# A two-layer language tower: the third normalization moved into the recurrent steps

### What is the reference?

```python
h = tok(x)                                       # embeddings
h = h + conv(layernorm(h))                       # state-space convolution
h = h + recurrent_experts(layernorm(h))          # 8 LSTM experts, top 2 of a router
h = h + attention(layernorm(h))                  # 8 heads of 64, then w_out and b_out
h = h + gated_experts(layernorm(h))              # 8 GELU experts, top 2

def layernorm(x, eps=1e-5):
    m, v = mean(x), var(x)
    return (x - m) / sqrt(v + eps)

# recurrent_experts: 8 steps, each over one sequence (512 tokens side by side),
# for both choices k and all experts e, with x masked to the tokens whose k-th choice is e:
gates = xt @ Wi + h @ Wh + b
i_, f_, g_, o_ = split(gates, 4)
c = sigmoid(f_) * c + sigmoid(i_) * tanh(g_)
h = sigmoid(o_) * tanh(c)
y = h @ Wo + bo                                  # times the router's share, summed over k and e
```

### What was edited?

- `norm3` as a stage of its own is gone. The last addition to sequence s in step s is its bias. In the units of step s + 1 follow its statistics (with expert 2), root (3), centering (4), high part (5), low part (6) and turn by TensorE (7), which is put into `XT[:, s]`, read no more by then. The last sequence is done behind the last unit, within the stage.
- Attention's weights are loaded and split in steps 1 and 2 of the recurrent stage.
- The expert weights are loaded from the start of `norm2` into a buffer of their own, and split in the routing stage: ScalarE's high parts of experts 0 and 1 ahead of its exponential and of the others behind `rows16`, VectorE's low parts at its end.
- The router's record holds the two one-hot sets (for the masks) and the summed shares (for the bias), turned separately. The bias is one fp32 product per step, behind the step's last output product, and is added without a weight.
- There are 5 mask buffers in place of 6.

```diff
+        for e in range(EXPERTS):
+            for name, at, width in (("Wi", 0, GD), ("Wh", GD, GD), ("Wo", 2 * GD, D)):
+                sp.dma_start(self.raw[:, e, at:at + width], self.d[name][e * P:(e + 1) * P, :]).then_inc(self.experts_in[e], 16)
         sp.wait_ge(self.later_in, 32)
+
+    def expert_high(self, act, e):
+        act.wait_ge(self.experts_in[e], 48)
+        for at, scale in ((0, WI_SCALE), (GD, WH_SCALE)):
+            self.nc.scalar.activation(self.wp[:, e, HI, at:at + GD], self.raw[:, e, at:at + GD], ACT.Copy, scale=scale)
+        self.nc.scalar.activation(self.wo[:, e, HI, :], self.raw[:, e, 2 * GD:], ACT.Copy, scale=WO_SCALE).then_inc(self.experts_hi, 1)
+
+    def expert_low(self, dve, e):
+        dve.wait_ge(self.experts_hi, e + 1)
+        for at, scale in ((0, WI_SCALE), (GD, WH_SCALE)):
+            self.nc.vector.scalar_tensor_tensor(self.wp[:, e, LO, at:at + GD], self.raw[:, e, at:at + GD], scale,
+                                                self.wp[:, e, HI, at:at + GD], ALU.mult, ALU.subtract)
+        self.nc.vector.scalar_tensor_tensor(self.wo[:, e, LO, :], self.raw[:, e, 2 * GD:], WO_SCALE, self.wo[:, e, HI, :],
+                                            ALU.mult, ALU.subtract)
...
-        bias_rows = m.sbuf("bias_rows", [P, 2, CHUNKS * D])
-        record = m.sbuf("record", [P, TILES, COLS])
+        record = m.sbuf("record", [P, 2, TILES, COLS])
...
-            sp.wait_ge(cleared, 1)
-            for t in range(CHUNKS):
-                for k in range(2):
-                    here = COLS * t + EXPERTS * k
-                    sp.dma_start(bias_rows[here:here + EXPERTS, k, t * D:(t + 1) * D], d["bo"]).then_inc(bias_in, 16)
+            load_bias_blocks(sp, bias_blocks, d["bo"], cleared, bias_in)
...
+            for n in range(2):
+                gate.expert_high(act, n)
             act.wait_ge(gap_ready, 1)
             A.activation(e[:, :], e[:, :], ACT.Exp).then_inc(exp_ready, 1)
-            act.wait_ge(bias_in, 32 * CHUNKS)
-            A.activation(bias_blocks[:, :, :], bias_rows[:, :, :], ACT.Copy, scale=OUT_SCALE)
             act.wait_ge(rows_psum, 1)
-            A.activation(rows16[:, :, :], psR[:, :, :], ACT.Copy).then_inc(rows16_ready, 1)
-            A.activation(rows[:, :, :], psR[:, :, :], ACT.Copy)
+            A.activation(rows16[:, :, :], psR[:, 0, :, :], ACT.Copy).then_inc(rows16_ready, 1)
+            for n in range(2, EXPERTS):
+                gate.expert_high(act, n)
+            act.wait_ge(rows_psum, 2)
+            A.activation(rows[:, :, :], psR[:, 1, :, :], ACT.Copy)
...
-            pe.wait_ge(record_ready, 1)
-            for b in range(SEQS):
-                last = nc.tensor.transpose(psR[:, b, :], record[:, b * CHUNKS:(b + 1) * CHUNKS, :].rearrange("p c j -> p (c j)"), ident[:, :])
-            last.then_inc(rows_psum, 1)
+            for n in range(2):
+                pe.wait_ge(record_ready, n + 1)
+                for b in range(SEQS):
+                    last = nc.tensor.transpose(psR[:, n, b, :], record[:, n, b * CHUNKS:(b + 1) * CHUNKS, :].rearrange("p c j -> p (c j)"),
+                                               ident[:, :])
+                last.then_inc(rows_psum, 1)
...
-            V.memset(bias_rows[:, :, :], 0.0).then_inc(cleared, 1)
-            own(V.memset(record[:, :, 2 * EXPERTS:], 0.0))
+            V.memset(bias_blocks[:, :], 0.0).then_inc(cleared, 1)
+            own(V.memset(record[:, 0, :, 2 * EXPERTS:], 0.0))
+            own(V.memset(record[:, 1, :, EXPERTS:], 0.0))
...
-            own(V.tensor_scalar(weights[:, 0, :], r1[:, :], 1.0 / OUT_SCALE, None, ALU.mult))
-            own.link(V.tensor_scalar(weights[:, 1, :], e[:, :], 1.0 / OUT_SCALE, None, ALU.mult))
             wide = lambda x: x.rearrange("p (t a) -> p t a", a=1).broadcast_to([P, TILES, EXPERTS])
-            own(V.tensor_tensor(logits[:, :, :], first[:, :, :], wide(weights[:, 0, :]), ALU.mult))
-            own.link(V.tensor_tensor(shares[:, :, :], second[:, :, :], wide(weights[:, 1, :]), ALU.mult))
-            V.tensor_tensor(shares[:, :, :], shares[:, :, :], logits[:, :, :], ALU.add)
+            own(V.tensor_tensor(first[:, :, :], first[:, :, :], wide(r1[:, :]), ALU.mult))
+            own.link(V.tensor_tensor(second[:, :, :], second[:, :, :], wide(e[:, :]), ALU.mult))
+            own.link(V.tensor_tensor(record[:, 1, :, 0:EXPERTS], first[:, :, :], second[:, :, :], ALU.add))
+            V.tensor_scalar(shares[:, :, :], record[:, 1, :, 0:EXPERTS], 1.0 / OUT_SCALE, None, ALU.mult).then_inc(record_ready, 1)
+            for n in range(EXPERTS):
+                gate.expert_low(dve, n)
...
-    BANKS, MASKS = 3, 6
+    BANKS, MASKS = 3, 5
...
+        STATS_AT, STD_AT, CENTER_AT, HI_AT, LO_AT, TURN_AT = 2, 3, 4, 5, 6, 7
+        outputs = []
+        for u in range(UNITS):
+            outputs.append(("unit", u))
+            if expert_of(u) == EXPERTS - 1:
+                outputs.append(("bias", step_of(u)))
+            if expert_of(u) == TURN_AT - 2 and step_of(u) >= 1:
+                outputs.append(("turn", step_of(u) - 1))
+        outputs.append(("turn", STEPS - 1))
+        output_index = {output: o for o, output in enumerate(outputs)}
+        added_until = lambda o: sum(kind != "turn" for kind, n in outputs[:o + 1])
+        normalized_in = lambda u, at: step_of(u) - 1 if step_of(u) >= 1 and expert_of(u) == at else None
...
+            def load_attention_weights(n):
+                if n >= 2:
+                    sp.wait_ge(att_lo, n - 1)
+                if n < 3:
+                    sp.dma_start(att_raw[:, n % 2, :], d[("w_q", "w_k", "w_v")[n]]).then_inc(att_in[n], 16)
+                else:
+                    sp.dma_start(att_raw[:, n % 2, :].rearrange("p (c d) -> p c d", d=D),
+                                 d["w_out"].rearrange("(c p) d -> p c d", p=P)).then_inc(att_in[n], 16)
...
-            load_masks(0)
-            load_weights(0)
-            load_weights(1)
-            for u in range(1, UNITS):
+            for u in range(UNITS):
                 load_masks(u)
-                if u + 1 < EXPERTS:
-                    load_weights(u + 1)
+                if EXPERTS <= u < 3 * EXPERTS and u % 4 == 0:
+                    load_attention_weights((u - EXPERTS) // 4)
...
             def output_bias(s):
-                for k in range(2):
-                    o = bias_output(s, k)
-                    if o >= 2:
-                        pe.wait_ge(out_added, o - 1)
-                    T.matmul(psY[:, o % 2, :], rows[:, s, :], bias_blocks[:, k, :], start=True, stop=True).then_inc(out_psum, 1)
+                o = output_index["bias", s]
+                free_bank(o)
+                T.matmul(psY[:, o % 2, :], rows[:, s, :], bias_blocks[:, :], start=True, stop=True).then_inc(out_psum, 1)
...
+                if e == EXPERTS - 1:
+                    output_bias(step_of(u))
+
+            def turn_normalized(s):
+                o = output_index["turn", s]
+                pe.wait_ge(norm_lo, s + 1)
+                free_bank(o)
+                for part in range(PARTS):
+                    for c in range(CHUNKS):
+                        last = T.transpose(psY[:, o % 2, :].bitcast(F16)[:, (part * CHUNKS + c) * P:(part * CHUNKS + c + 1) * P],
+                                           parts[:, part, c * D:(c + 1) * D], ident16[:, :])
+                last.then_inc(out_psum, 1)
...
-                    if u < EXPERTS:
-                        pe.wait_ge(weights_ready, u + 1)
-                    else:
+                    if u >= EXPERTS:
                         pe.wait_ge(hidden_lo, u - EXPERTS + 1)
                     pe.wait_ge(xm_ready, u + 1)
                     for g in order(u)[:2]:
                         gate(u, g)
                 if u >= 2:
                     output_product(u - 2)
+                if u < UNITS and normalized_in(u, TURN_AT) is not None:
+                    turn_normalized(normalized_in(u, TURN_AT))
                 if u < UNITS:
                     for g in order(u)[2:]:
                         gate(u, g)
-                    if u >= EXPERTS and expert_of(u) == 1:
-                        output_bias(step_of(u))
+            turn_normalized(STEPS - 1)
...
-            def split_high(e):
-                act.wait_ge(weights_in[e % 2], 48 * (e // 2 + 1))
-                for at, scale in ((0, WI_SCALE), (GD, WH_SCALE)):
-                    A.activation(wp[:, e, HI, at:at + GD], raw[:, e % 2, at:at + GD], ACT.Copy, scale=scale)
-                A.activation(wo[:, e, HI, :], raw[:, e % 2, 2 * GD:], ACT.Copy, scale=WO_SCALE).then_inc(hi_weights, 1)
...
+            def attention_weights_high(n):
+                act.wait_ge(att_in[n], 16)
+                here = slice(n * INNER, (n + 1) * INNER)
+                A.activation(att_wp[:, HI, here], att_raw[:, n % 2, :], ACT.Copy, scale=ATT_WO_SCALE if n == 3 else QK_SCALE).then_inc(att_hi, 1)
+
+            def deviation(s):
```

(195 more changed lines are left out.)

41 lines of the change are left out of this document (18 added, 23 removed).

### What does the profiler show before the change?

How to read it: one execution, slowest core, us unless ns; L and a number is a source line. 1 busy time by engine, 2 the same in 40 slices (tenths; PEclk the granted TensorE clock), 3 DMA queues, 4 the chain that set the end, 5 groups by cost and what they waited for, 6 DMA issues and landing times. The chain is left out here.

```text
span 1704.7 us, 30383 instructions
## 1 busy us (share of the span) xinstructions
PE 1414.7 (83%) x10964; PEld 780.5 (46%) x10964; DVE 1337.2 (78%) x2230; ACT 1018.0 (60%) x1339; POOL 458.0 (27%) x375
## 2 busy tenths in 40 slices
PE   0476368999999999999996488888888887669998
PEld 0332223444444444444443224555554554437776
DVE  8876589888988888888888577876786763548888
ACT  2210476555655565555554438888887887538886
POOL 7253100000000000000000527877777878200000
PEclk9998599999999999999998669999999998569999
DMA  3000141111110110111000232332133200100000
GB/s 90 14 0 1 59 115 30 25 24 20 26 22 23 26 25 19 26 25 21 24 13 1 54 70 54 75 76 57 23 74 77 65 12 2 51 1 8 12 15 17
DMA packets 64467, 58.51 MB, mean 34 GB/s; under 512 B 10352, under 2 KB 60368, under 8 KB 64336
## 3 DMA queue, kind: packets, MB, share of 16 engines
q1 hardware_dynamic: 63312, 54.66, 13.6%
q0 software_dynamic: 1024, 2.10, 0.5%
HBM read 29.27 MB, written 2.23 MB: 18 GB/s over the span
## 5 line engine op out<-in xcount | busy, mean ns | idle before, releaser
L878 ACT ACTIVATE lstm_gates<-lstm_ps,lstm_bias 128x1024 f32<-128x1024 f32 x248 | 275.1, 1112 | 267.4 <-PE lstm_ps L821 264.1
L816 PE MATMUL lstm_ps<-lstm_masked_x,lstm_weight_parts 128*128 128x512 f16 x1488 | 366.9, 385 | 22.4 <-DVE lstm_output_weight_parts L913 21.2
L1318 POOL TENSOR_TENSOR att_prob_parts<-att_prob,att_prob_parts 128x512 f16<-128x512 f32 x256 | 304.5, 1195 | 134.0 <-ACT att_prob_parts L1303 131.7
L821 PE MATMUL lstm_ps<-lstm_hidden_parts,lstm_weight_parts 128*128 128x512 f16 x1344 | 326.6, 379 | 0.0
L497 POOL TENSOR_TENSOR norm_parts<-norm_norm,norm_parts 128x512 f16<-128x512 f32 x24 | 28.1, 1176 | 831.1 <-DVE norm_norm L482 815.8
L1302 ACT ACTIVATE att_prob<-att_psS,att_prob_gain 128x512 f32<-128x512 f32 x256 | 183.8, 718 | 84.9 <-PE att_psS L1172 80.5
L816 PEld LDWEIGHTS lstm_ps<-lstm_masked_x,lstm_weight_parts 128*128 128x128 f16 x1488 | 144.0, 99 | 194.0 <-DVE lstm_output_weight_parts L913 25.5
L821 PEld LDWEIGHTS lstm_ps<-lstm_hidden_parts,lstm_weight_parts 128*128 128x128 f16 x1344 | 131.5, 98 | 158.6 <-issue 0.2
L1303 ACT ACTIVATE att_prob_parts<-att_psS,att_prob_gain 128x512 f16<-128x512 f32 x256 | 184.0, 719 | 0.0
L1364 DVE TENSOR_REDUCE att_max<-att_psM 128x1 f32<-128x512 f32 x256 | 163.1, 685 | 14.5 <-PE att_psM L1202 13.3
L1243 PEld LDWEIGHTS att_psV<-att_v_ones,att_prob_parts 128*128 128x128 f16 x3072 | 126.3, 99 | 89.6 <-POOL att_prob_parts L1318 41.5
(11 more groups left out here) (264 smaller groups left out, 2187.0 us busy)
## 6 DMA issues: line engine op xcount, KB each, us to landing
lstm_mask<-mask_rows SPq DMA_DIRECT2D x128, 128.0 KB, 3.9
att_q_twice<-att_qk SPq DMA_DIRECT2D x64, 128.0 KB, 2.3
att_k_parts<-att_qk SPq DMA_DIRECT2D x64, 128.0 KB, 2.4
att_q_lo_shift<-att_qk SPq DMA_DIRECT2D x32, 128.0 KB, 2.4
att_k_hi_ones<-att_qk SPq DMA_DIRECT2D x32, 128.0 KB, 2.3
lstm_weights<-in_Wi SPq DMA_DIRECT2D x8, 256.0 KB
lstm_weights<-in_Wh SPq DMA_DIRECT2D x8, 256.0 KB
routing_w<-in_we SPq DMA_DIRECT2D x16, 128.0 KB, 2.6
```

Source lines behind the costliest of these rows:

```text
L816: last = T.matmul(ps[:, (n - 1) % BANKS, k, :], wp[:, e, a, g * D:(g + 1) * D], xm[:, u % 2, k, b, :], start=x == 0, stop=first and x == 2)
L821: last = T.matmul(ps[:, (n - 1) % BANKS, k, :], wp[:, e, a, GD + g * D:GD + (g + 1) * D], hp[:, e, k, b, :], start=False, stop=x == 2)
L878: A.activation(gates[:, g, :, :], ps[:, (n - 1) % BANKS, :, :], ACT.Tanh if g == CELL else ACT.Sigmoid, bias=bias[:, at:at + 1], scale=1.0 ...
L1318: nc.gpsimd.tensor_tensor(pp[:, n % 4, LO, :], prob[:, n % 4, :], pp[:, n % 4, HI, :], ALU.subtract).then_inc(p_lo, 1)
```

### How long did it take before?

| | before |
|---|---|
| time, median of 3 runs | 1706.97 us (1706.1 to 1710.07) |
| the profiled execution: its time, its span | 1706.45 us, 1704.7 us |
| busy over the span: PE, DVE, ACT, POOL | 83%, 78%, 60%, 27% |
| routing stage | first instruction at 183.8 us, VectorE's last ends at 193.7, next stage starts at 199.5 |
| recurrent stage | 199.5 to 931.4 us |
| `norm3` | 932.3 to 959.1 us; attention's first instruction at 959.8 |
| busy in 500 to 600 us, within the recurrent stage: PE, DVE, ACT | 98.0, 88.4, 56.2 us |
| from one unit to the next, late in the recurrent stage | 11.03 us |
| a table load of ScalarE, in the `norm3` stage | 1.28 us |

### What did the forecast say?

TensorE was taken to bound seven of the eight recurrent steps, VectorE step 0. The terms -19 + 2 - 11 + 9 - 3 - 18 = -40 us gave 1667 us, with a range from 1656 to 1684.

### Faster or slower?

The edit saved 2.4% of the run time.

The changed kernel takes 1666.99 us (median of 4 runs, 1665.81 to 1669.17) against 1706.87 us before: ratio 0.9764, 95% interval 0.9747 to 0.9781, or 40 us less. The profiled execution took 1666.63 us, with a span of 1664.8 us (1704.7 before).

The account below looks back on a forecast made before the run.

Parts of the forecast that it names:

- step 0: First recurrent step, bound by VectorE: taking low halves of expert weights out of seven of its turns saves 11 us.
- steps 1 to 7: Recurrent steps bound by TensorE: one bias product without the wait, less eight transposes, saves 2.7 us per step, 19 us over seven.
- the stalls: In the recurrent steps, from the inserted normalization: 2 us allowed in all.
- routing: Routing stage: eight low splits of expert weights move its end from 199.5 to about 208 us, 9 us later.
- The inserted work stays under the margin: Recurrent steps: insertions, one per expert, mostly stay under 3.3 us between chosen hidden state and its product.
- the price: Step 0: low halves of the expert weights cost VectorE 1.6 us each with the output weights.
- the first product, forecast 3 us sooner: Start of the recurrent stage: the first gate product waits for masks, no longer for weights until 210.1 us, 3 us less.
- The end: Last add to attention: only the last sequence's work, about 8.5 us, and a barrier of 1.5 are left; 18 us saved.
- Attention's weights early bring nothing: Attention's start: loading its weights early gains nothing, as its first product also waits for GpSimd's 6.96 us of fills.

### Why was the prediction right?

Forecast: 1667 us, faster. Measured: 1667.0 us. The main mechanisms held, but the hit to a tenth of a microsecond is luck: step 0 fell 2.9 us short, steps 1 to 7 gave 3.0 more than forecast with the stalls, routing cost 2.1 less. By the two traces the stages changed give 42.4 us; 1.8 less ahead of the second normalization and 0.6 from attention on are within what these stretches differ by from trace to trace.

**The main cause.** Two parts make most of the 40 us. One is the third normalization of seven sequences done inside the steps, in the shadow of TensorE (that is, on other engines while TensorE, which sets the pace, goes on). As a stage it cost 28.4 us between the last add and attention, where 10.6 are left; with the stage put back alone the kernel took 1684.7 us, 17.9 more. The other is the second fp32 bias product per step and the wait of 2.0 us for its PSUM bank, which VectorE freed only at the end of its turn; with the two products per step put back alone, at their old place, it took 1691.1 us, 23.2 more. What each was worth in the steps is also seen in the traces, as told next; early expert weights add some 4 us.

**Steps 1 to 7: 19 us saved less 2 of stalls was forecast, 20.0 measured.** The 2 us of stalls did not come: TensorE waits for no other engine in these steps of the changed kernel. TensorE's timeline in one step of the kernel before:

```profile
389.10 1.02 PE L830 MATMUL lstm_psY<-routing_bias_blocks,routing_rows 128*128 128x512 f32 x2
392.11 1.13 PE L830 MATMUL lstm_psY<-routing_bias_blocks,routing_rows 128*128 128x512 f32 x2 [1.98 <-DVE model_h L969]
393.07 1.46 PE L816 MATMUL lstm_ps<-lstm_masked_x,lstm_weight_parts 128*128 128x512 f16 x6
```

and in the changed kernel, around the bias product and around the transposes:

```profile
466.52 1.08 PE L877 MATMUL lstm_psY<-routing_bias_blocks,routing_rows 128*128 128x512 f32 x2
467.44 1.46 PE L856 MATMUL lstm_ps<-lstm_masked_x,routing_weight_parts 128*128 128x512 f16 x6
...
533.62 0.61 PE L896 MATMUL lstm_psY<-model_ident,lstm_norm_parts 128*128 128x128 f16 x8
534.06 1.46 PE L856 MATMUL lstm_ps<-lstm_masked_x,routing_weight_parts 128*128 128x512 f16 x6
```

From start to start, the two products and the wait take 3.97 us of a step in the kernel before; in the changed one the product takes 0.92 and the eight transposes 0.45: 2.6 us saved, seven times 18.2. The rest, 1.8 us, is in step 1 of the trace of the kernel before, where the granted clock was 0.57 from 298 to 302 us, behind the wait: the products ran in part at the lower level of 1.2 GHz.

**The inserted work stays under the margin: right, for a reason the forecast did not have.** The forecast held each insertion against a margin of 3.3 us, from when VectorE has chosen a unit's hidden state to when TensorE starts its product, as if every unit had that margin anew. With a table switch (two loads and a root, 2.8 us) added to each of 49 units, each under the margin, the kernel took 1727.6 us, 60 more. With one more per step it took 1668.7 us, 0.7 more by the ratios and within their intervals. From one chosen state to the next, the loop through ScalarE and VectorE takes 9.97 us where it catches up, and TensorE's unit 11.03, so only 1.06 us per unit can be won back. A switch in every unit makes the loop 2.1 us longer each time, and the margin was used up in three units. The normalization takes up to 1.9 of the 3.3 us and has given them back by expert 7.

The Trainium skill, ScalarE: Activation LUTs, section What ACT_TABLE_LOAD costs, gives 1283 ns for the load and another 1380 ns of drain, 2.66 us for each change of set. The trace agrees with the load, 1.28 us. It shows no drain: the first load starts at 497.68 us, 0.01 behind the end of the activation before it, the root at 498.98, 0.02 behind its load, and load, root and load back end 2.9 us after they began; an estimate from the Trainium skill's figures for two changes is 5.3 us.

**Step 0: 11 us less was forecast, 8.1 measured.** The step that failed is the price: the low halves of the expert weights at 1.6 us a set, out of seven of VectorE's turns. A set takes 1.41 us from start to start, since the listed durations overlap, and set 1 had fallen into VectorE's wait for the first gates: from the first product to the first hidden state it is 7.8 us before and 7.7 after. Six turns pay, 6 x 1.4 = 8.4 us. Of the 8.1 some 1.3 are the luck of one trace: the five other kernels with the same step 0 took 57.5 to 57.7 us for it, not 56.2, at a lower granted clock at its start.

**Routing: 9 us more was forecast, 6.9 measured.** The same 1.41 us make 1.5 us of the difference: eight sets take 11.3 us, where 12.8 were counted. Of the 11.3, 4.6 us fill time in which VectorE had been done and the stage went on, as the masks' rows were copied and stored. Together with the first product, forecast 3 us sooner and 3.3 measured, this part is worth 4.5 us by the traces. Put alone into the kernel before, early expert weights gave 3.6 us (1704.0 us): the part moves work from one place where VectorE is the limit to another.

**The end: 18 us forecast, 17.9 measured.** Bias, statistics, root, split and turn of the last sequence took 9.7 us where 8.5 were forecast, and the way into the next stage 0.9 where 1.5 were; the two misses nearly cancel.

**Attention's weights early bring nothing: borne out as far as can be seen.** Attention's first product stands 7.0 us behind the start of the stage with and without its weights ready, held by GpSimd's two fills of a single row, 3.5 us each. With the weights late the kernel took 1669.4 us, 2.2 more by the ratios and less than their intervals, so a small gain stays open. VectorE's split, which the profile of the kernel before names as what released this product, had been a false trail.

### What carries over to other kernels?

Work put on other engines beside the bounding one is paid from a stock, the lead of the other engines, which refills only by the difference between the bounding engine's period and the period of the loop that feeds it. Read both periods, and spread insertions so that the stock is back before the next. A second use of a double buffer within one turn of its consumer can wait until the consumer empties it at the turn's end; making one such product of two saved over three times what one takes (3.05 us a step against 0.92). Price moved work from start to start, not by listed durations.

### What was not expected of the hardware?

- VectorE's splits of 128 x 512 are listed with 684 ns and start 0.6 us apart; for a set of three, summed durations give 1.65 us where 1.41 pass.
- A switch of ScalarE's tables there and back cost the two loads, 2 x 1.28 us, and gaps of 0.02 us around them.
- GpSimd's fill of one partition with 4096 fp16 took 3.5 us, so two held up a stage for 7.0 us.
- With the same instructions, step 0 took 56.2 us in one kernel and 57.5 to 57.7 us in five others. TensorE had been idle before it, and the granted clock of its first 6 us was 0.77 in the one and 0.50 to 0.53 in the others.
